# Attention rounds of three steps instead of two in a transformer layer on eight cores

**Trace summary.** One profiled execution on the slowest core, in us unless ns is written; L12 is line 12 of the kernel. 1 busy time (PEld: TensorE's weight loads), 2 busy tenths in 40 slices (PEclk: granted clock), 3 DMA queues, 4 the chain that ended last, 5 costly groups with the idle time before them and its releaser, 6 DMA issues.

```text
span 1947.2 us, 47494 instructions; the slowest of 8 cores (1936.8 to 1947.2 us)
## 1 busy us (share of the span) xinstructions
PE 1878.6 (96%) x17760; PEld 926.3 (48%) x17760; DVE 1193.1 (61%) x1921; ACT 1095.9 (56%) x1243; POOL 270.0 (14%) x451
## 2 busy tenths in 40 slices
PE   5998999999999999999999999999999999999998
PEld 3544555555555554444444444444444444444443
DVE  5721555455655667666666666666666566678678
ACT  2325998899999935444444444444444353525250
POOL 2011323331123300000000000000000000001010
PEclk9999999999999999999999999999999999999999
DMA  9633556563236767888888777777778687678966
GB/s 240 200 44 80 82 97 95 92 116 62 46 63 106 129 193 180 152 151 152 152 152 152 130 130 130 130 130 130 130 132 131 173 283 221 188 231 248 281 208 231
DMA packets 109998, 290.77 MB, mean 149 GB/s; under 512 B 14032, under 2 KB 42704, under 8 KB 96592
## 3 DMA queue, kind: packets, MB, share of 16 engines
q0 software_dynamic: 48864, 148.92, 46.4%
q1 hardware_dynamic: 60912, 138.81, 22.1%
HBM read 394.64 MB, written 60.82 MB: 234 GB/s over the span
## 4 chain that ended last, share of the span: by engine, by line
PE 91%; issue 3%; DVE 2%; DMA 2%; ACT 1%; DVEq 0%; SPq 0%; ACTq 0%; POOLq 0%
PE PS_C L747 14%; PE PS_B L747 14%; PE PS_A L747 11%; PE PS_D L608 7%; PE PS_D L550 6%; PE PS_B L839 5%; PE PS_C L839 5%; PE PS_D L839 4%; PE PS_A L839 4%; PE PS_D L619 3%; PE PS_B L541 3%; PE PS_D L639 3%; PE PS_A L588 2%; PE PS_C L588 2%; PE PS_B L588 2%
## 5 line engine op out<-in xcount | busy, mean ns | idle before, releaser
L747 PE MATMUL PS_B<-arena 128*128 128x512 bf16 x1280 | 302.4, 379 | 0.3 <-DVE arena L1217 0.3
L747 PE MATMUL PS_C<-arena 128*128 128x512 bf16 x1280 | 291.9, 379 | 0.0
L993 ACT ACTIVATE arena<-arena 128x1024 bf16<-128x1024 bf16 x160 | 161.2, 1051 | 205.9 <-PE PS_C L839 95.6
L920 ACT ACTIVATE arena<-arena 128x1024 bf16<-128x1024 bf16 x256 | 254.7, 1046 | 0.0
L747 PE MATMUL PS_A<-arena 128*128 128x512 bf16 x1024 | 231.8, 379 | 0.9 <-DVE arena L1240 0.7
L1174 DVE TENSOR_TENSOR arena<-arena 128x1024 bf16<-128x1024 bf16 x320 | 215.5, 682 | 0.7 <-ACT arena L920 0.7
L747 PEld LDWEIGHTS PS_B<-arena 128*128 128x128 bf16 x1280 | 125.2, 98 | 151.2 <-issue 0.5
L747 PEld LDWEIGHTS PS_C<-arena 128*128 128x128 bf16 x1280 | 125.2, 98 | 151.0
L906 ACT ACTIVATE arena<-PS_A 128x1024 bf16<-128x1024 f32 x171 | 174.8, 1022 | 16.4 <-PE PS_A L588 15.1
L906 ACT ACTIVATE arena<-PS_C 128x1024 bf16<-128x1024 f32 x170 | 173.8, 1023 | 17.5 <-PE PS_C L588 16.1
L906 ACT ACTIVATE arena<-PS_B 128x1024 bf16<-128x1024 f32 x171 | 174.8, 1022 | 10.1 <-PE PS_B L588 8.7
(11 more groups left out here) (136 smaller groups left out, 2361.2 us busy)
## 6 DMA issues: line engine op xcount, KB each, us to landing
arena<-dws SPq DMA_DIRECT2D x288, 256.0 KB, 5.2
arena<-gwt POOLq DMA_DIRECT2D x32, 1024.0 KB, 10.4
arena<-uwt POOLq DMA_DIRECT2D x32, 1024.0 KB, 10.1
dws<-dwt POOLq DMA_DIRECT2D x64, 512.0 KB, 12.6
arena<-xt SPq DMA_DIRECT2D x16, 1024.0 KB, 12.4
arena<-wq POOLq DMA_DIRECT2D x128, 128.0 KB, 4.3
arena<-wo POOLq DMA_DIRECT2D x96, 128.0 KB, 3.9
arena<-xt SPq DMA_DIRECT2D x32, 256.0 KB, 4.5
```

The lines of the kernel that those rows point to most:

```text
L747: m = e.matmul(BK(bank), w[:, c * P:(c + 1) * P], factor_x(j, c), start=(first and c == 0), stop=(c == 7), skip_group_check=not first)
L920: e.activation(v, v, AF.Copy, bias=-128.0, scale=1.0).then_inc(a_cen, 1)
L993: e.activation(dst, RG(ring_of(g, qt)), AF.Copy, bias=c, scale=1.0).then_inc(a_dcen, 1)
```

**Timings so far.**

| what | value |
|---|---|
| time, median of 3 runs | 1951.58 us (1948.72 to 1954.34) |
| profiled execution | 1948.73 us, span 1947.2 us |
| TensorE busy in the span | 1878.6 us (96%) |
| ScalarE busy in the span | 1095.9 us (56%) |
| 500 to 600 us of the span: TensorE, ScalarE, VectorE busy | 99.11, 95.69, 55.91 us |
| copy of a unit out of the context bank (L1077) | 690 ns |
| division, part 0: sum (L1085) and reciprocal (L1088) | 0.42 and 1.75 us |
| division, part 1: two products (L1093) | 0.87 us |

**Reference program.**

```python
# attention, on layernorm(x)
q = (x @ Wq + bq).reshape(B, S, 32, 64).transpose(0, 2, 1, 3)
k = (x @ Wk + bk).reshape(B, S, 8, 64).transpose(0, 2, 1, 3)
v = (x @ Wv + bv).reshape(B, S, 8, 64).transpose(0, 2, 1, 3)
k = jnp.repeat(k, 4, axis=1)
v = jnp.repeat(v, 4, axis=1)
scores = jnp.einsum('bhqd,bhkd->bhqk', q, k) / np.sqrt(64)
attn = jax.nn.softmax(scores, axis=-1)
ctx = jnp.einsum('bhqk,bhkd->bhqd', attn, v)
x = x + ctx.transpose(0, 2, 1, 3).reshape(B, S, 2048) @ Wo + bo
# feed-forward, on layernorm(x)
Wg = (gate_w - 128.0) * gate_scale[:, None]   # Wu, Wd alike
h = jax.nn.silu(hidden @ Wg.T) * (hidden @ Wu.T)
x = x + h @ Wd.T
```

**Modification.** A round takes three scores, then the contexts and sums of up to three steps (after the end of a unit up to five, to catch up), then its share of a fill tile. There are 174 rounds instead of 258. The contexts now follow up to the last step of the round before; a new unit starts only in the round after the old one has ended. The sums of a step follow its context. A fill tile is spread over three or four rounds instead of five or six, and loads, bias additions and weight pieces are placed anew for the shorter count. The buffers stay as they are.

```diff
         for i_ in range(23):
-            share[i_] = list(range(1 + i_ * 127 // 23, 1 + (i_ + 1) * 127 // 23))
+            share[i_] = list(range(1 + i_ * 84 // 23, 1 + (i_ + 1) * 84 // 23))
         for i_ in range(24):
-            share[23 + i_] = list(range(128 + i_ * 128 // 24, 128 + (i_ + 1) * 128 // 24))
+            share[23 + i_] = list(range(85 + i_ * 86 // 24, 85 + (i_ + 1) * 86 // 24))
+
+        CTX_AT, n_ = {}, 0
+        for k in range(174):
+            CTX_AT[k] = []
+            while n_ < min(3 * k, 512) and (not CTX_AT[k] or n_ % 8):
+                CTX_AT[k].append(n_)
+                n_ += 1
 
         def ctx_steps(k):
-            n = [2 * k - 3, 2 * k - 2]
-            if n[1] % 8 == 0:
-                n = n[:1]
-            if n[0] % 8 == 1:
-                n = [n[0] - 1] + n
-            return [m for m in n if 0 <= m < 512]
-
-        def sum_steps(k):
-            return [m for n in ctx_steps(k) if n % 4 == 3 for m in range(n - 3, n + 1)]
+            return CTX_AT[k]
 ...
-            w8 = [{1: 3.4, 3: 3.4}.get(len(ctx_steps(k)), 2.4 if sum_steps(k) else 4.4)
-                  for k in ks]
+            w8 = [10.1 - 1.5 * len(ctx_steps(k)) for k in ks]
 ...
         DIV_AT, todo = {}, []
-        for k in range(258):
-            todo += [(m // 8, part) for m in sum_steps(k) if m % 8 == 7 for part in range(2)]
+        for k in range(174):
+            todo += [(m // 8, part) for m in ctx_steps(k) if m % 8 == 7 for part in range(2)]
             if todo and k not in last_of_tile:
                 DIV_AT[k] = todo.pop(0)
         DIV_END = todo
 ...
-            for k in range(258):
-                for n in (2 * k, 2 * k + 1):
+            for k in range(174):
+                for n in (3 * k, 3 * k + 1, 3 * k + 2):
                     if n < 512:
                         scores(n)
                 for n in ctx_steps(k):
                     context(n)
-                for n in sum_steps(k):
                     softmax_sums(n)
                 if k in FILL_AT:
```

More of the change, by code:

```diff
@@ L356, in place @@
             for piece in pieces:
-                while at in WO_AT:
+                while len(WO_AT.get(at, [])) == 2:
                     at += 1
-                WO_AT[at] = piece
+                WO_AT.setdefault(at, []).append(piece)
                 at += step
@@ L363, in build_program @@
         q_end = {FILL[i_][1]: ks[-1] for i_, ks in share.items() if FILL[i_][0] == "Q"}
[L364 to L367, removed]
+        place([(0, 0, 98, c_) for c_ in range(16)], 10, 3)
+        place([(1, 1, 114, c_) for c_ in range(16)], 58, 3)
+        place([(2, 2, 98, c_) for c_ in range(16)], w_end[3], 1)
+        place([(3, 3, 114, c_) for c_ in range(16)], w_end[7], 0)
         place([(4, 0, 0, c_) for c_ in range(16)], q_end[31], 1)
@@ L1103, in join_projection @@
                 e.bn_stats(bns[tm][:, n * 6:(n + 1) * 6], XC(w)).then_inc(v_wst, 1)
-            for k in range(258):
-                for m in sum_steps(k):
+            for k in range(174):
+                for m in ctx_steps(k):
                     if m % 8 == 7:
@@ L1504, in load_xr @@
                 e.dma_start(XR(tm), x2d[tm * P:(tm + 1) * P, :]).then_inc(q_xr[XRS[tm]], 16)
[L1506 to L1509, removed]
+            for k in range(174):
+                if k < 80 and k % 5 == 3:
+                    join_bias(k // 5)
+                if k == 85:
                     for w in range(4):
@@ L1632, in gpsimd_program @@
             coming = [(4, c) for c in range(4)]
-            for k in range(258):
-                if k < 128 and k % 8 == 5:
-                    j = k // 8
+            for k in range(174):
+                if k < 80 and k % 5 == 3:
+                    j = k // 5
                     e.wait_ge(q_xc[j % 4], 16 * (j // 4 + 1))
@@ L1652, in gpsimd_program @@
                 if k and (coming or k in WO_AT):
-                    e.wait_ge(p_score, min(2 * k, 512))
-                if coming:
-                    t, c = coming.pop(0)
+                    e.wait_ge(p_score, min(3 * k, 512))
+                for t, c in coming[:2]:
                     if c == 0:
@@ L1658, in gpsimd_program @@
                     load_wq(t, c)
-                if k in WO_AT:
-                    i, n, kb, c = WO_AT[k]
+                coming = coming[2:]
+                for i, n, kb, c in WO_AT.get(k, []):
                     if c == 0 and i in (2, 3):
```

**Estimate beforehand.** TensorE and ScalarE were taken to bind attention together. TensorE's 16 us gain returns as a wait before the third score; 1951.6 + 1, + 5 for the divisions, gives some 1956 us, range 1940 to 1967.

**Effect.** The kernel now needs 1.6% more time.

The changed kernel took 1984.16 and 1980.00 us, 1.0164 times the kernel before (95% interval 1.0138 to 1.0190): slower by some 32 us, where 1956 us was forecast. (Only executions in which neither die lagged are compared here.)

The account below looks back on a forecast made before the run.

Parts of the forecast that it names:

- TensorE alone: Attention: 171 rounds of three at 2.84 us take 486 us where 256 rounds of 1.96 take 502, 16 us less.
- loop of scores and exponentials: Attention, over two rounds: third score needs the previous round's last exponential; 5.88 us, 2.94 per round, returning the whole gain.
- fewer changes of matmul shape: TensorE in attention: each change of matmul shape costs about 0.10 us, 0.20 per round, with 171 rounds instead of 256.
- the rival of the prediction, uneven rounds: Attention: uneven rounds stretch the loop to 2.98 us, with the tail 1964 us; chance of slower overall 0.37.
- The wait for the divisions: Before the output projection: five halves still queued at the last context, so TensorE waits about 5 us for unit 61's division.
- the sum: Whole kernel: 1951.6 us before, plus 1, plus 5 for the wait for the divisions, some 1956 us.

**Why the prediction was wrong.**

**The main cause.** The kernel became 1.64% slower because TensorE ran out of instructions more often in attention: it halts where one 16 KB packet of its instructions ends and the next, held up while weight pieces (loads of Wq and Wo) fill the DMA engines, is not there yet, and part of the time the granted clock then falls to 0.50. These halts, idle time over 0.3 us not ahead of a score, rose from 9.3 to 22.8 us per core and the time at half clock from 8.1 to 18.8 us; attention went from 528.1 to 548.6 us. With 28 of the 32 query weight tiles not loaded (and the divisions placed earlier), the same rounds of three had 8.3 us of halts and 523.0 us of attention. The second cause is the queue of divisions: 5.9 us of gap before the output projection, and 1.8 us by which that projection, begun at half clock, took longer (63.9 for 62.1 us). Placing divisions earlier took both away, and the ratio went from 1.0164 to 1.0093.

**The round itself was priced right, in part by luck.** The prediction had TensorE alone at 2.84 us per round of three, 16 us less in all, and a loop of scores and exponentials (the third score waits for the last exponential of the round before) at 2.94 us, which gives the 16 us back. Undisturbed rounds have a median of 2.94 us, and the third score was seen to wait for that exponential. But it did so 42 times and for 11.1 us in all on one core, not in each of 171 rounds and for 17 us, so TensorE alone must have gained less than forecast too: the gain and the wait were both put too large, and the two errors nearly cancel. The mean of the undisturbed rounds is 2.992 us, 0.997 per step, where rounds of two have 2.000, 1.000 per step: over 512 steps 1.4 us less, where the prediction had 1 more. So fewer changes of matmul shape did bring next to nothing, in the main for the reason given. Nor was it the rival of the prediction, uneven rounds: they lift the mean above the median by 8 us in all after, and by 10 before.

**The wait for the divisions was right, its size a little short.** Forecast were about 5 us; measured 5.9, and the half clock that follows was not thought of.

**The step that failed is the sum**, 1951.6 + 1 + 5. It multiplied a quiet round by the number of rounds and so took everything else in attention over unchanged, without a reason. But rounds with a halt or half clock are no small rest: 11.4 per core before, 20.2 after. They took 38.3 and 98.1 us; at the pace of the undisturbed rounds they would have taken 22.8 and 60.6. That is 15.5 us lost before and 37.5 after, 22.0 us more; less the 1.4 us of the quiet rounds it is the 20.5 us by which attention grew, to 0.1 us. The profile before showed such halts already, as "issue" ahead of matmuls that wait for nothing: up to 2.3 us each on core 2, and one of 6.7 us on core 0. And on core 4, from which the quiet round was read at 500 us (TensorE busy for 99.11 us of the 100 that follow), this is the stretch from 300 to 400 us, with TensorE busy for 93.21:

```profile
300.00:400.00 100.00, 93.21 (x2014) 54.13 (x2016) 53.16 (x66) 88.49 (x94) 30.53 (x50) 0.98 0.58 96
```

Each of the 35 half-clock stretches in attention after, and of the 15 before, began behind an idle time of TensorE.

**Why more halts in rounds of three.** In good part because of where the packet edges happen to fall. 128 waits that are already met, put on TensorE ahead of attention, move the edges by half a packet; the rest of the program stays, and attention begins 9 us later. The halts then lie half a packet further on, and the two kernels (that of three with the divisions earlier) come close: 14.2 us with rounds of two, 16.7 with rounds of three, where they had 9.3 and 23.9. Counted with the idle time ahead of scores, and without waits for other engines, it is 16.0 and 20.2, where they had 12.5 and 24.0. Attention differs by 8.2 us (532.4 and 540.6) instead of 20.4. The ratios differ by 0.14% (1.0137 and 1.0151) instead of 0.93%, but they are known to 0.4 and 0.3% only. It is not how the pieces of the query weights are bunched (the kernel before with these bunched more: 10.2 us of halts), and not the long run of small matmuls (broken up by fill matmuls: 22.7 us).

The late part of attention is a case of its own. From 600 us on, where the changed kernel sends two pieces of the output weights in a round and the kernel before one, such halts take 6.4 us per core after and 1.8 before; 4.8 us are left without the query weights, and 5.2 against 2.8 with the edges moved. With the pieces of both weights spread a little the changed kernel had 4.6 us there; sent one by one they were not tried.

The Trainium skill's page "Runtime: NRT & Kernel Launch", section "Instruction fetch mechanics", says that instructions are refilled in 16 KiB blocks of 256, and that the cost of crossing a block's edge is mostly hidden. By the first, the trace agrees: packets of 16 KB, and halts at multiples of 243 profiled instructions. On the second the measurement decides: some 22 us per core were not hidden here.

**Open.** Only two placements of the edges were tried, one of them the given one, each profiled once, so what rounds of three cost on the average of all placements is not known; the 8.2 us of attention that are left at the second one are explained in part only, and include half-clock time (12.1 and 17.7 us). That the packets come late because of the weight pieces is shown by taking loads away; by what rule the queue lets them through is not. The kernel before was not run without its query weights.

**What to carry to other kernels.**

Before pricing a new order of work, take from the trace what share of the stage is disturbed rounds and what ends them: here a gain of some ten microseconds was smaller than what halts at instruction packets gave or took. Where TensorE stops in the middle of a run of matmuls for "issue", count instructions from halt to halt; if the counts are multiples of one number, move the stream by half of that with waits that are already met and time it again, before calling a reordering bad or good. And where small work of another engine is given a slot per round, count the slots when the rounds become fewer.

**What the runs showed of the hardware.**

An instruction packet of TensorE (16 KB, some 243 profiled instructions, about 5.7 us of this attention) began 4 us or more after the edge before it had been passed about 9 times per core between 200 and 440 us, while weight pieces kept 0.6 to 0.7 of the DMA engines busy; TensorE halted for up to 4.7 us for it, and went on 1.1 to 1.7 us after the packet had ended. With the query weights away, the same matmuls lost 8.3 us instead of 23.9. A halt can cost more than itself: the long one at 627 us lasted 3.58 us and was followed by more than 5 us at a granted clock of 0.50. And 128 waits that are already met delayed attention by 9 us.
